# Turning attention's probabilities by transposing DMAs instead of TensorE, P times V two heads later

## The edit

GpSimd writes the normalised probabilities at once as their high f16 part (`pn[:, HI]`, scaled by 16384). VectorE makes the low part from `probs` and a scaled reciprocal (`p_lo`). For each part SyncE issues one transposing DMA from `pn` to one of two buffers of `pT`, so there are two a head. TensorE's ten transposes and ScalarE's four evictions go. `pv` now goes by blocks of 128 query tokens, 30 matmuls of 128 columns where there were 12 of 128 to 512, and runs two heads after its scores instead of one. The head loops are unrolled by two. At the end of a stage the first half of the output projection for three of the four token tiles stands ahead of the last head's `pv`. The residual's loads of stages 1 to 3 are issued ahead of the heads. The scratch for dynamic DMAs, which serves the indirect gathers of the experts too, is given as 8192 bytes.

```diff
-        pT = sb("pT", [P, 2, 1280], F16)
+        pn = sb("pn", [P, 2, 1280], F16)
+        pT = sb("pT", [P, 2, 2, 10, P], F16)
...
+        erecS = sb("erecS", [P, TT], F32)
...
+        zrow = xr[:, 0, :].bitcast(F16)
...
+        def turns(g, u):
+            return 8 * (g - u) + 16
...
+            def turn(h, u, b):
+                g = H * b + h
+                for part, done in enumerate(("pn_hi", "pn_lo")):
+                    sp.wait_ge(s[done], 4 * g + 4)
+                    sp.sem_inc(s["sseen"])
+                    if part == 0 and not (isinstance(g, int) and g < 2):
+                        sp.wait_ge(s["pv_mm"], g - 1)
+                        sp.sem_inc(s["sseen"])
+                    sp.dma_start_transpose(pT[:, u, part], pn[:, part, :]).then_inc(turned[u][part], 16)
...
+                heads(sp, lambda h, u, b=b: turn(h, u, b))
...
-                def norm(h, b=b):
+                def norm(h, u, b=b):
                     g = H * b + h
                     for i, t in enumerate(ROWS):
                         pool.wait_ge(s["rec_ok"], 4 * g + i + 1)
+                        if i == 0 and not (isinstance(g, int) and g == 0):
+                            pool.wait_ge(turned[1 - u][HI], turns(g - 1, 1 - u))
                         pool.sem_inc(s["pseen"])
-                        pool.tensor_scalar(probs[:, span(t)], probs[:, span(t)], erec[:, t:t + 1], 1.0,
-                                           ALU.mult, ALU.mult).then_inc(s["pn_ok"], 1)
+                        pool.tensor_scalar(pn[:, HI, span(t)], probs[:, span(t)], erec[:, t:t + 1], SP_,
+                                           ALU.mult, ALU.mult).then_inc(s["pn_hi"], 1)
...
-                def pt_hi(i, g, TB=TB):
-                    act.wait_ge(s["pt_mm"], 4 * g + settled(i))
-                    act.activation(pT[:, HI, seen(KEYS[i])], TB[i], ACT.Copy, scale=SP_).then_inc(s["pt_hi"], 1)
...
-                def pt_lo(i, g, TB=TB):
-                    k = KEYS[i]
-                    dve.wait_ge(s["pt_hi"], 4 * g + settled(i))
-                    dve.scalar_tensor_tensor(out=pT[:, LO, seen(k)], in0=TB[i], scalar=SP_, in1=pT[:, HI, seen(k)],
-                                             op0=ALU.mult, op1=ALU.subtract).then_inc(s["pt_lo"], 1)
+                def p_lo(g, u):
+                    for i, t in enumerate(ROWS):
+                        dve.wait_ge(s["pn_hi"], 4 * g + i + 1)
+                        if i == 0:
+                            dve.wait_ge(s["recs_ok"], g + 1)
+                            if not (isinstance(g, int) and g == 0):
+                                dve.wait_ge(turned[1 - u][LO], turns(g - 1, 1 - u))
+                            dve.sem_inc(s["seen"])
+                        dve.scalar_tensor_tensor(out=pn[:, LO, span(t)], in0=probs[:, span(t)], scalar=erecS[:, t:t + 1],
+                                                 in1=pn[:, HI, span(t)], op0=ALU.mult, op1=ALU.subtract).then_inc(s["pn_lo"], 1)
...
+                    dve.wait_ge(s["rec_ok"], 4 * gs + 4)
+                    dve.sem_inc(s["seen"])
+                    dve.tensor_scalar(erecS[:], erec[:], SP_, None, ALU.mult).then_inc(s["recs_ok"], 1)
...
-                if do_idx:
-                    topk(bi)
                 if ph + 1 < B:
-                    kv_lo(ph + 1)
+                    topk(bi, {1: lambda: o_lo(H - 1, g), 3: lambda: kv_lo(ph + 1)})
                 else:
+                    if do_idx:
+                        topk(bi, {1: lambda: o_lo(H - 1, g)})
+                    else:
+                        o_lo(H - 1, g)
...
-                def turn(g, TB=TB):
-                    pe.wait_ge(s["pn_ok"], 4 * g + 4)
-                    for i, k in enumerate(KEYS):
-                        for t in range(k, TT):
-                            ins = pe.transpose(TB[i][:, tok(t - k)], probs[:, OFF[t] + k * P:OFF[t] + (k + 1) * P], ident[:])
-                        ins.then_inc(s["pt_mm"], 1)
-                def pv(i, g, bs=bs):
-                    pe.wait_ge(s["pt_lo"], 4 * g + i + 1)
-                    k = KEYS[i]
-                    for n, (a, c) in enumerate(PASSES):
-                        ins = pe.matmul(OB[:, k * P:S], vv[:, bs % 2, a, k, :], pT[:, c, seen(k)],
-                                        start=(i == 0 and n == 0), stop=(i == TT - 1 and n == 2))
-                    ins.then_inc(s["pv_mm"], 1)
-                def q_project(h, bs=bs, between=None):
-                    hh = hT[:, bs % 2]
-                    for k in range(KT):
-                        if k == KT - 1 and between:
-                            between()
-                        ins = three(PJ[1][:], [((lambda a: wq[:, a, k, bass.ds(h * HD, HD)]), (lambda c: hh[:, c, k, :]))],
-                                    k == 0, k == KT - 1)
-                    ins.then_inc(s["q_mm"], 1)
+                def pv(t, g, u, bs=bs):
+                    if t == TT - 1:
+                        W(pe, s["o_lo"], g)
+                        for part in range(2):
+                            pe.wait_ge(turned[u][part], turns(g, u))
+                    for k in range(t + 1):
+                        for n, (a, c) in enumerate(PASSES):
+                            ins = pe.matmul(OB[:, tok(t)], vv[:, bs % 2, a, k, :], pT[:, u, c, block_of(t, k), :],
+                                            start=(k == 0 and n == 0), stop=(k == t and n == 2))
+                    if t == 0:
+                        ins.then_inc(s["pv_mm"], 1)
...
                     project(PJ[0], wqi, h, hT[:, bi % 2]).then_inc(s["qi_mm"], 1)
-                    q_project(h, between=(lambda: turn(gs - 1)) if prev else None)
-                    if not prev:
+                    q_project(h)
+                    if isinstance(h, int) and h == 0:
                         pe.wait_ge(s["kv_lo"], 3 * bi + 3)
                     logit(gi, 0, qiT)
                     logit(gi, 1, qiT)
-                    if prev:
-                        pv(0, gs - 1)
-                        pv(1, gs - 1)
+                    if late:
+                        pv(3, gs - 2, u)
                     logit(gi, 2, qiT)
-                    if prev:
-                        pv(2, gs - 1)
+                    if late:
+                        pv(2, gs - 2, u)
                     logit(gi, 3, qiT)
-                    if prev:
-                        pv(3, gs - 1)
+                    if late:
+                        pv(1, gs - 2, u)
+                        pv(0, gs - 2, u)
                     scores(h)
...
-                pe.wait_ge(s["o_lo"], H * (bs + 1))
-                out_head(0, True, False)
-                with pe.Fori(1, H // 2) as h:
-                    out_head(h, False, False)
+                def first_half(tiles):
+                    out_head(0, True, False, tiles)
+                    with pe.Fori(1, H // 2) as h:
+                        out_head(h, False, False, tiles)
+                pe.wait_ge(s["o_lo"], H * bs + H // 2)
+                pe.wait_ge(s["sm_ok"], 4 * (g + 1))
+                first_half(range(TT - 1))
+                for t in reversed(range(TT)):
+                    pv(t, g, 1)
                 if ph + 1 < B:
                     kv(ph + 1)
                 else:
                     ln_transpose(ph + 2, ph)
+                pe.wait_ge(s["o_lo"], g + 1)
+                first_half((TT - 1,))
...
-    nc = bacc.Bacc("TRN2", target_bir_lowering=False, num_devices=1)
+    nc = bacc.Bacc("TRN2", target_bir_lowering=False, num_devices=1, dynamic_dma_scratch_size=8192)
```

More of the change, by code:

```diff
@@ L118, in attention_block @@
         erec = sb("erec", [P, TT], F32)
+        erecS = sb("erecS", [P, TT], F32)
         cT = sb("cT", [P, KT * B], F32)
-        scT = sb("scT", [P, KT * B], F32)
+        scT = cT
         warm = sb("warm", [P, 1], F32)
-        zrow = sb("zrow", [P, 2 * D], F16)
+        zrow = xr[:, 0, :].bitcast(F16)
         stage = oT[:].rearrange("p a h s -> p (a h s)").bitcast(F32).rearrange("p (c n) -> p c n", c=4)
@@ L129, in attention_block @@
         gtmp = rl[:].rearrange("p a s -> p (a s)")
-        gabs = pT[:].rearrange("p a s -> p (a s)").bitcast(F32)[:, 0:1024]
+        gabs = pT[:].rearrange("p u a k s -> p (u a k s)").bitcast(F32)[:, 0:1024]
         GROW = {2: 0, 5: 1}
@@ L148, in attention_block @@
             w_hi w_lo w_lo2 xn_stat xn_sd xn_ok lnT_mm ln_aff ln_hi ln_lo kv_mm kv_hi kv_lo iw_ok
-            qi_mm qi_hi qi_lo logit_mm relu_ok acc_ok q_mm q_hi q_lo score_mm sm_ok exp_ok rec_ok pn_ok
-            pt_mm pt_hi pt_lo pv_mm o_hi o_lo wo_mm wo_t x2_ok x2_st ga_in dchain mask_ok pscale seen pseen zero_ok zero_st""".split()
+            qi_mm qi_hi qi_lo logit_mm relu_ok acc_ok q_mm q_hi q_lo score_mm sm_ok exp_ok rec_ok recs_ok pn_hi pn_lo
+            pv_mm o_hi o_lo wo_mm wo_t x2_ok x2_st ga_in dchain mask_ok pscale seen pseen sseen zero_ok zero_st""".split()
         s = {n: sem("a_" + n) for n in names}
@@ L156, in attention_block @@
```

(161 more changed lines are left out.)

10 lines of the change are left out of this document (3 added, 7 removed).

## What the kernel has to compute

```python
qi, ki, iw = hadamard(x @ wq_idx), hadamard(x @ wk_idx), x @ w_iw     # indexer, 16 heads of 128
logits = relu(einsum('bthd,bsd->bhts', qi, ki))
I = where(causal, einsum('bth,bhts->bts', iw, logits), NEG)
vals, idx = top_k(I, 64)
q, k, v = x @ wq, x @ wk, x @ wv                                      # 16 heads of 128, one k and one v
scores = einsum('bthd,btkd->bhtk', q, k[idx]) * hd ** -0.5
p = softmax(where(valid, scores, NEG))
o = einsum('bhtk,btkd->bthd', p, v[idx])
x = x + ga * (o.reshape(B, S, H * hd) @ wo)
```

## Where the time went without the edit

| | us |
|---|---|
| median of 3 runs | 2066.28 (2065.28 to 2066.35) |
| the profiled execution's span | 2060.5 |
| TensorE busy in it | 1882.0 (91%) |
| VectorE busy | 1410.2 (68%) |
| ScalarE busy | 977.9 (47%) |
| GpSimd busy | 525.9 (26%) |
| heads of stage 1, from about 225 to 402 | 177 |
| heads of stage 4, from about 950 to 1064 | 114 |

### Its profile

The page is one execution under the profiler, slowest core; times in us unless marked ns, Lnnn a source line. Parts: engine busy times, 40 slices in busy tenths (PEclk is TensorE's granted clock), DMA queues, the critical chain, the costliest instruction groups (busy, mean ns, idle before and its releaser), DMA issues. The chain is left out here.

```text
span 2060.5 us, 41049 instructions
## 1 busy us (share of the span) xinstructions
PE 1882.0 (91%) x12896; PEld 1158.2 (56%) x12896; DVE 1410.2 (68%) x3016; ACT 977.9 (47%) x2015; POOL 525.9 (26%) x634
## 2 busy tenths in 40 slices
PE   8468699999999999998997799999999999999995
PEld 6223365545555455554554444488877878774442
DVE  4857776677767776777763644567777777777776
ACT  3143456506554256534652333356666665663331
POOL 1920112101111012101220372133333333334540
PEclk9789799999999999999998899999999999999998
DMA  9580000001000200001002384468887888856765
GB/s 342 210 325 0 0 0 0 0 8 60 0 0 0 67 0 0 0 21 46 0 0 72 134 306 158 178 242 290 284 292 273 286 282 286 289 211 234 262 197 174
DMA packets 92618, 284.77 MB, mean 138 GB/s; under 512 B 9608, under 2 KB 11144, under 8 KB 85392
## 3 DMA queue, kind: packets, MB, share of 16 engines
q1 hardware_dynamic: 68496, 143.51, 20.3%
q0 software_dynamic: 24064, 140.52, 19.2%
HBM read 216.87 MB, written 67.13 MB: 138 GB/s over the span
## 5 line engine op out<-in xcount | busy, mean ns | idle before, releaser
L1749 PE MATMUL fb<-tiles,wp 128*128 128x256 f16 (+3 forms) x3456 | 331.4, 255 | 11.8 <-DVE rhf L1552 10.8
L357 POOL TENSOR_SCALAR probs<-probs,erec 128x512 f32<-128x512 f32 (+3 forms) x256 | 132.0, 535 | 815.2 <-DVE erec L702 815.2
L1749 PEld LDWEIGHTS fb<-tiles,wp 128*128 128x128 f16 (+1 forms) x3456 | 298.6, 106 | 39.6 <-DVE rhf L1552 17.8
L1689 PE MATMUL fb<-wide,wp 128*128 128x512 f16 x1056 | 237.6, 382 | 4.8 <-DVE wp L1479 4.8
L1479 DVE SCALAR_TENSOR_TENSOR wp<-raw,wp 128x2816 f16<-128x2816 f32 (+1 forms) x92 | 203.1, 2208 | 50.6 <-ACT wp L1280 50.6
L779 PE MATMUL PJ<-hT,wide 128*128 128x512 f16 x768 | 177.2, 383 | 19.7 <-DVE iw L587 19.7
L466 ACT ACTIVATE probs<-probs,nmx 128x512 f32<-128x512 f32 (+3 forms) x256 | 140.5, 550 | 107.4 <-DVE nmx L712 107.4
L779 PE MATMUL PJ<-hT,wq 128*128 128x512 f16 x768 | 184.8, 381 | 1.8 <-ACT rl L391 1.8
L1689 PEld LDWEIGHTS fb<-wide,wp 128*128 128x128 f16 x1056 | 103.9, 99 | 131.5 <-DVE wp L1479 5.4
L1280 ACT ACTIVATE wp<-raw 128x2816 f16<-128x2816 f32 (+1 forms) x92 | 167.6, 1822 | 12.6 <-DMA raw<-in_w13s 12.6
L642 DVE SCALAR_TENSOR_TENSOR idx<-rl,iw,idx 128x128 f32<-128x128 f32 x240 | 134.3, 585 | 49.8 <-ACT rl L424 49.8
(11 more groups left out here) (241 smaller groups left out, 3074.4 us busy)
## 6 DMA issues: line engine op xcount, KB each, us to landing
raw<-in_w13s SPq DMA_DIRECT2D x44, 512.0 KB, 4.3
sorted_scratch<-zrow SPq DMA_DIRECT2D x20, 1024.0 KB, 13.2
tiles<-sorted_scratch SPq DMA_DIRECT2D x32, 512.0 KB, 4.5
expert_scratch<-yb SPq DMA_DIRECT2D x32, 512.0 KB, 4.3
raw<-in_w2s SPq DMA_DIRECT2D x44, 256.0 KB, 2.9
xt<-in_x SPq DMA_DIRECT2D x20, 256.0 KB, 4.3
wo<-in_wmod SPq DMA_DIRECT2D x4, 1024.0 KB, 10.6
oT<-in_wqi SPq DMA_DIRECT2D x4, 1024.0 KB, 7.8
```

The lines of the kernel that those rows point to most:

```text
L357: pool.tensor_scalar(probs[:, span(t)], probs[:, span(t)], erec[:, t:t + 1], 1.0, ALU.mult, ALU.mult).then_inc(s["pn_ok"], 1)
L1689: ins = pe.matmul(bank[slot][:], wp13[:, wslot_, a, a0:a0 + P], hT[:, c, k, blk(b)], start=(i == 0), stop=(i == 11))
L1749: ins = pe.matmul(HB[ct][0:m, g, 0:w], wp13[:, u, a, a0:a0 + m], xT[:, u, c * KT + k, 0:w], start=(n == 0), stop=(n == 11))
```

## A guess before measuring

TensorE was taken to bound stages 1 to 3, with VectorE and ScalarE's loop near it afterwards. Savings of 38 us there, 11 in stage 4 and 6 at stage ends gave 2066 - 55 = 2011 us, 1990 to 2050 in 8 cases of 10.

## On the chip

The edit saved 2.9% of the run time.

| | before | after |
|---|---|---|
| median of 4 runs, us | 2066.32 (2065.28 to 2070.68) | 2008.30 (2004.81 to 2010.07) |
| span of the profiled execution | 2060.5 | 2007.5 |
| TensorE busy | 1882.0 | 1819.3 |
| VectorE busy | 1410.2 | 1441.6 |
| ScalarE busy | 977.9 | 896.4 |

The ratio of the times is 0.9712, 95% interval 0.9690 to 0.9735: 58 us less. A head is measured between the starts of VectorE's low part of q, the mean of ten heads from the fifth on; stages 1 to 3 are averaged.

What follows compares the result with a forecast made beforehand.

Steps and rivals of the forecast that it cites:

- What bounds stages 1 to 3: Stages with an indexer: TensorE is the bound, 172.8 us busy of 177; ten f32 transposes a head, 1.09 us, leave it.
- The size of that term: Heads of stages 1 to 3: VectorE and ScalarE's loop gives 10.25 us a head; 0.8 saved 48 times, 38 us.
- Small matmuls in P times V cost nothing more: P times V: 30 matmuls of 128 columns instead of 12 keep 3,840 columns a head at no added cost.
- The DMAs hide behind two heads: Two new 320 KB transposing DMAs a head: up to some 4.5 us each hide behind the two heads of delay.
- the case of over 6 us: Transposing DMAs over 6 us, one after the other: 12.5 us a head in every stage, 2220 us; slower overall given 0.19.
- Stage 4 would save 0.7 us a head: Stage without an indexer, 7.1 us a head before: 0.7 us saved 16 times, 11 us.
- as much work: VectorE in a head: keeps the same amount of work, now from SBUF; no time added for it.
- one tiny operation: VectorE in a head: the only operation the change adds, given no size in us.
- the buffers and the DMAs: Stage 4: single buffers of probabilities and their halves, and transposing DMAs, come near TensorE's 5.9 us, limiting the saving to 0.7.
- TensorE's need: Stage 4 after the change: TensorE would need 5.9 us a head.
- The ends of the stages: Stage ends: other work lies under the last head's turn, saving 6 us.
- the largest term: Heads of stages 1 to 3: transposes leave TensorE, the bound; 0.8 us saved 48 times, 38 us.

## Looking back

### Why the prediction was right in its sum though each of its three terms was off

The prediction was 2011 us, 1990 to 2050, and the kernel takes 2008.3. It was added up as 38 us from the heads of stages 1 to 3, 11 us from stage 4, and 6 us from the ends of the stages.

**What bounds stages 1 to 3: right, and this is the main cause.** The kernel is faster because ten f32 transposes a head left TensorE in the stages where TensorE never waits. They held it 1.09 us, and a head went from 11.16 to 10.11 us, 47 us over the heads of the three stages. With ten such transposes of a constant put back into the kernel after, into 42 heads of these stages and 14 of stage 4, a head of stages 1 to 3 took 11.20 us, their heads 42.7 us more, and the kernel 2056 us. With the transposes of the kernel before replaced by four f16 matmuls of zeros that hold TensorE half as long, its evictions and delay kept, a head took 10.73 us and the kernel 2044 us instead of 2066 to 2069. ScalarE lost 81.5 us of work (977.9 to 896.4 busy): with the transposes back and its evictions still gone, a head was as long as before the change, so that relief won nothing in the heads.

**The size of that term: too small.** It was taken, from no row, that VectorE and ScalarE would close a loop of 10.25 us above TensorE's 10.0, so 0.8 us a head (11.1 less 10.25 is 0.85, which makes 41 us over 48 heads and not 38). They did not: TensorE stayed busy without a gap (120.00 of 120 us) and the head fell to TensorE's own 10.11. 38 us should have been 47, or 50 with the three last heads, whose transposes fall into the ends of the stages.

**Small matmuls in P times V cost nothing more: right within 0.04 us a head.** 30 matmuls of 128 columns hold TensorE 1.67 us for 3,840 columns, 2.30 a nanosecond; the twelve wider ones held it 1.63. In the Trainium skill, "TensorE: Matmul & The Clock Gate", Part 1, section "Wait — 56ns, not 53.3ns?" states about 55.6 ns for a matmul of 128 columns at the full clock; 1.67 us over 30 is 55.7 ns, and the trace agrees.

**The DMAs hide behind two heads: right.** They land 3.4 us after the issue, 4.8 at most, where up to 4.5 us had been allowed, and TensorE never waits for one in the heads of stages 1 to 3; the case of over 6 us did not come. The second head of delay is what hides them. With P times V one head after the scores, TensorE waited for the DMA in every head (232.1 us in 60 waits, 4.05 us in the one shown), the granted clock stood at 0.50 behind the wait, a head took 17.03 us and the kernel 2357 us in its one run. The change without its delay is 14% slower than the kernel before.

**Stage 4 would save 0.7 us a head: this step failed.** It saved nothing: a steady head went from 7.21 to 7.19 us, and the heads from 108.5 to 110.0 us in all, the loss lying in the first four steps (29.0 to 30.9). The 1.09 us did leave TensorE, which then waited 1.0 to 1.3 us a head for VectorE's low part of q; ten transposes put back there cost no time. The prediction let VectorE keep "as much work" and get "one tiny operation", and named the buffers and the DMAs as what comes near. VectorE's own loop is what stood there. Without the indexer's work it goes from softmax to the parts of q, of the output and of the probabilities and back, one after the other. The change took 1.1 us of waits for ScalarE out of it and put other time in their place: 0.30 us for the scaled reciprocal, 0.24 because the four operations that make the low part of the probabilities became longer, 0.28 of waiting for that low part before the one buffer of probabilities may be written again, and some 0.24 of short gaps more. Busy time went from 5.27 to 5.85 us a head, waits for the exponentials stayed at 0.73 and 0.75, and the loop closed at 7.19 us again. With the low part of the probabilities made for 8 columns only in each piece of stage 4, which cuts it from 1.94 to 0.63 us, a head took 6.48 us and the kernel 1997.5 us. TensorE's need was judged about right: 5.9 us forecast, 6.07 busy a head after. As far as the runs show, it is chance that the old and the new head came out alike within 0.02 us: with TensorE's turn made half as long in the kernel before, its head of stage 4 took 6.91 us.

**The ends of the stages: right in kind, too small.** 6 us were taken. The three passages between stages gave 14.0 us, some 3 of them the last heads' transposes, and the last passage gave nothing (1.3 us more). Before, TensorE waited 2.40, 0.50 and 1.42 us at the end of stage 1 for the last head, and ran P times V in 2.9 us, at a granted clock of 0.52, instead of some 1.7. This is read from the timelines; no run had the ends of the stages changed alone.

So the heads of stages 1 to 3 gave 9 us more than forecast and the ends 7 more (14.0 less 1.3, against 6), while stage 4 fell 12.5 short (1.5 lost, 11 forecast), and these nearly cancel; the 4.2 us more ahead of stage 1 in the profiled execution belong to no part of the change. The mechanism of the largest term was foreseen; that the forecast lies 3 us from the result is luck. The unrolling of the loops, the earlier loads of the residual and the given scratch were not run alone.

### What to carry to other kernels

Work moved off the busiest engine paid by its full length where that engine had no gap, and not at all in the stage where another engine's serial chain lay close behind; read each stage's waits, and sum up the next engine's chain with the work that the change adds to it, before multiplying a saving by the number of heads. A move to the DMA queues exchanges engine time for latency, so it needs enough pipeline depth for the landing time, counted from the last producer, here the low part. The depth was worth more here than the wait it hides: without it a head grew by 6.9 us for a wait of some 4, as the granted clock stood at 0.50 behind the wait.

### What the runs showed of the hardware

- A transposing DMA of 128 x 1,280 f16 elements (320 KB) within SBUF lands in 3.4 us, near a plain 256 KB load's 2.9 us. It is cut finely: the queue's packets rose from 68,496 to 236,432, some 1,312 for each of the 128 DMAs, about 250 bytes each.
- It keeps the DMA engines busier for its bytes. In a window of stage 2's heads, where little else moves, their share is 0.35 at 66 GB/s; among the experts of the same run it is 0.79 at 281 GB/s. Scaled up, that is an estimate of 190 against 356 GB/s with all engines busy. The Trainium skill, "Advanced Engine Details and Errata", section "X-Bar Transpose (TRN2)", expects 350 to 400 GB/s and calls these DMAs as fast as regular ones. For the landing time the trace nearly agrees, for the engines' share it does not, and the measurement decides.
- TensorE's clock answers to waits of a few us. With a wait of about 4 us in each head, the window behind one of 4.05 us was granted 0.50, and over 230 us of such heads 0.79, where the kernel after has 1.00.
- The low part of 8 columns took about 0.16 us (0.63 for four), that of 320 columns on average 0.48: on VectorE a large share of a short operation does not shrink with its columns.
- The same VectorE operation for the low part of the probabilities took about 0.06 us longer at each width in the kernel after: 0.75, 0.61, 0.48 and 0.34 us for 512, 384, 256 and 128 columns, against 0.69, 0.55, 0.42 and 0.28. It now reads the probabilities from SBUF instead of PSUM and takes its factor from a tile instead of a constant; which of the two costs the time, no run shows.
